# Gate sums in one bank a step, and the maxima's scores read two banks at a time

## The chip, the cores and the metric

The kernel runs on all 8 cores of one Trainium2 chip, one image a core, with no traffic between cores. The metric is the device time in microseconds (us) of the slowest core. Each core has TensorE (PE in the rows), VectorE (DVE), ScalarE (ACT), GpSimd (POOL) and a queue of DMA issues (SP). Each engine works through its own list of instructions in order and waits on semaphores. PE writes its sums into eight PSUM banks of 128 partitions by 512 float32 columns, which DVE and ACT can read and write.

## The reference

One image has 4096 tokens of 256 channels. Cut to what matters:

```python
x = x + relu(attention(ln(x)) @ Wo + bo)        # 32 channels a token, softmax over 4096 tokens
t = x.reshape(4096, 256)
# recurrence over 4096 tokens, on ln(t)
i = sigmoid(x_t @ U_i + b_i + h @ V_i);  f = ...   # f is not used
g = tanh(x_t @ U_c + b_c + h @ V_c)
o = sigmoid(x_t @ U_o + b_o + h @ V_o)
c = h * c + i * g
h = o * tanh(c)
out = t + hs
```

## The kernel before, in words

**Segments.** The recurrence is cut into 64 segments of 64 tokens that run side by side, so one step of the recurrence works on 64 columns, and every segment is warmed up over 48 tokens before its own: 112 steps in all. At the end a comparison says whether the warm-up sufficed; a slower path for the other case is not taken here. Two steps make one tile of 128 tokens, and there are 32 tiles.

**Stages.** First a stage of eight groups normalises x and makes keys, queries and values. Then the main loop runs over 32 tiles `u`, each cut into 8 slots `c`, one for each 512 keys. The recurrence trails three tiles behind (`LAG = 3`) and its first 58 steps lie in the main loop, two a tile, four slots each. The other 54 steps form the tail; from step 62 each is split in two halves of the channels.

**A slot of the main loop.** In every slot PE makes four score matmuls for the next slot (`score`, 128 columns each, two banks in turn), one matmul of 512 columns for the row maximum of the next tile (`peak`, four slots ahead), and two times four matmuls that mix the values (`mix_high`, `mix_low`). ACT takes the exponential twice (`exp_full`, `exp_high`), POOL subtracts the two (`low_weights`), DVE reduces the peak's bank to one column (`read_peak`). In the slots that the tables `WHEN` and `STEP` name, the engines do the rest of the tile: in slot 6 the maximum is turned into a row (`turn_max`), in slot 2 the normalised tokens are turned (`turn_tokens`), in slot 3 the mixed values (`turn_mix`), in slot 4 they are projected (`project_out`). On DVE the projected row is scaled in slot 4 (`attended_scaled`) and added to x in slot 5 (`attended_added`, which signals `t_ready`). `turn_max` waits for `t_ready`, since both use the bank `misc`.

**A step of the recurrence.** In its slot 2 (and 6 for the second step of a tile) PE multiplies the hidden state with the gate weights; every number is split into two 16-bit parts (`h_hi`, `h_lo`, `V_hi`, `V_lo`), so a step has 36 matmuls of 64 columns: 24 for the two gates i and g (`state_high`, `state_low`), and a slot later 12 for the output gate o (`output_products`). ACT takes the tanh of i and g (`gates`) and, two slots later, of o (`output_gate`), DVE forms the cell and hidden state (`input_gate`, `cell_sum`, `kept_hidden`, `kept_low`). The inputs' share of the gates (`input_products`, line 1168) is made for both steps of a tile at once: 42 matmuls of 128 columns.

**Banks before.** Banks 0 and 1 hold i and g of two tiles in turn, bank 2 holds o (and two areas in which DVE and ACT keep tanh and the hidden state), banks 3 and 4 the scores, bank 5 the peak, bank 6 the mix, bank 7 `misc`. With one bank for the peak, `peak(u, c)` waits until the peak before it has been read.

**Set-up inside the loop.** The weights U and V are split in tiles 0 and 1: ACT rounds them (`high_V`, `high_U`), DVE multiplies again and subtracts (`low_V`, `low_U`, lines 484 and 489).

**Halved steps.** In the tail DVE's order for the two halves is `cell_half` (i·g, then the sum with the old cell) of half 0, then of half 1, and then `high_half`, `low_half` and `kept_half`.

Of the kernel before, what the change touches and what calls it, by code (L numbers as in the profile page):

```python
# [7 lines left out]
def metaformer_layer(nc, x, Wq, bq, Wk, bk, Wv, bv, Wo, bo,  # L8
# [18 lines left out]
    P = 128  # L27
# [29 lines left out]

    LEAD = 4
    WHEN = {'copy_mix': 2, 'turn_mix': 3, 'copy_turned': 4, 'project': 4, 'attended': 4, 'stats': 6, 'roots': 7, 'norm': 9, 'turn_tokens': 10, 'high': 11, 'low': 10, 'turn_max': 6, 'row': 6, 'added': 5, 'root': 7, 'shifted': 7}
    STEP = {'state': 2, 'output': 3, 'gates': 3, 'cell': 3, 'tanh': 5, 'hidden': 5, 'inputs_o': 3, 'o_gate': 5, 'cell_sum': 4, 'hidden_lo': 5, 'state_lo': 2}  # L60
    GATE_INPUTS = ((-3, 0, 23), (-2, 23, 24), (-1, 24, 28))
# [9 lines left out]
    with ctx:  # L71
# [3 lines left out]
        def sem(name):  # L75
            return ctx.enter_context(nc.semaphore(name))

        bank = [ctx.enter_context(nc.psum_tensor(f"bank{i}", [P, 512], f32)) for i in range(8)]
# [3 lines left out]
        z_ig, z_o, score_ps, peak_ps, mix_ps, misc = bank[0:2], bank[2], bank[3:5], bank[5], bank[6], bank[7]  # L82
        z_half = (z_ig, (peak_ps, mix_ps))
# [51 lines left out]
        t_ig, t_o, t_c = sb("t_ig", [P, 2 * S]), sb("t_o", [P, KC, SEGS]), sb("t_c", [P, KC, SEGS])  # L135
# [11 lines left out]
        peaks_ready, tops_turned, tops_spread, tops_back, var_scaled, wo_ready, conv_ready, weights_ready = (  # L147
            sem("peaks_ready"), sem("tops_turned"), sem("tops_spread"), sem("tops_back"), sem("var_scaled"), sem("wo_ready"), sem("conv_ready"), sem("weights_ready"))
        V_high, U_high, edge_rows = sem("V_high"), sem("U_high"), sem("edge_rows")
# [31 lines left out]

        def wait(eng, s, value):

            if value > 0:
                eng.wait_ge(s, value)
# [39 lines left out]
        def z_gates(n):  # L225
            k = n % PER
            return z_ig[n // PER % 2][:, k * 2 * S:(k + 1) * 2 * S]

        z_tanh, z_hidden = (z_o[:, k * S:(k + 1) * S].rearrange("p (k b) -> p k b", b=SEGS) for k in (PER, PER + 1))
# [148 lines left out]
        def _(dve):  # L378
# [102 lines left out]
            def low_V(g):  # L481
                dve.wait_ge(V_high, g + 1)
                cols = slice(g * C, (g + 1) * C)
                V.scalar_tensor_tensor(V_lo[:, :, cols], V_raw[:, :, g, :], halves[g] * 0.5 * Z, V_hi[:, :, cols], ALU.mult, ALU.subtract)

            def low_U(g):
                dve.wait_ge(U_high, g + 1)
                cols = slice(g * C, (g + 1) * C)
                last = V.scalar_tensor_tensor(U_lo[:, :, cols], U_raw[:, :, g, :], U_by[:, g:g + 1], U_hi[:, :, cols], ALU.mult, ALU.subtract)
                if g == 2:  # L490
                    last.then_inc(weights_ready, 1)
# [6 lines left out]
            def recurrence_setup(u, c):  # L498

                if u == 0:  # L500
                    if c < 3:
                        state_peaks(c)
                    if c == 3:
                        spread_tops(misc, 4, 2)
                    if c == 4:
                        spans()
                    if c == 5:
                        scale_out_bias()
                        low_V(0)
# [904 lines left out]
```

## Time and profile before

| | before |
|---|---|
| three runs, median (lowest to highest) | 619.58 us (619.57 to 620.92) |
| profiled execution, its own time | 620.34 us |
| its span, slowest core (all cores) | 618.5 us (614.9 to 618.5) |
| PE, DVE, ACT, POOL busy, share of the span | 87%, 81%, 74%, 59% |
| the chain that ended last, by engine | PE 72%, DVE 14%, ACT 6%, issue 4% |
| the costliest lines of that chain | L1168 20%, L1081 11%, L527 9% |

Busy time is counted from the start of an instruction to the end of its last result. Matmuls overlap one another, so a row's duration is longer than what a matmul holds the engine: the distance between two starts tells that. The chain is followed back from the last instruction, so a line that is costly in the table but absent from the chain is hidden behind other work.

### The profile page before, as it was taken

The numbers are of one execution on the slowest core, as the hardware profiler recorded it, in microseconds if no ns is written. First come the engines' busy times: TensorE is split into PE (matmuls) and PEld (weight loads), VectorE is DVE, ScalarE is ACT, GpSimd is POOL, SyncE is SP. The second block draws the span as 40 slices with busy tenths as digits, with TensorE's granted clock in tenths as the row PEclk, the third lists the DMA queues.
The fourth block names the chain that finished last, engine by engine and source line by source line (L and its number), as shares of the span: only waits on it lengthen the run. The fifth ranks groups of instructions, "written<-read, shape, count | busy, mean of one in ns | idle before, by whom it ended". The sixth has DMA issues, their size and how long they took to land.

```text
span 618.5 us, 25879 instructions; the slowest of 8 cores (614.9 to 618.5 us)
## 1 busy us (share of the span) xinstructions
PE 538.2 (87%) x10325; PEld 465.1 (75%) x10325; DVE 504.1 (81%) x1834; ACT 456.3 (74%) x1187; POOL 367.5 (59%) x404
## 2 busy tenths in 40 slices
PE   0688565899999999999999999999987999999994
PEld 0465243688878878887887888888787899999993
DVE  3797489778888888888888888899866798888885
ACT  2599365889998998999899899989985444445442
POOL 7265454888888888888888888888884000000000
PEclk9999666899999999999999999999989999999997
DMA  7900000000000000000000000000000121111111
GB/s 153 240 7 2 2 1 0 3 3 3 4 3 2 3 4 2 4 2 3 4 3 2 4 3 3 4 2 3 3 3 3 36 55 30 33 33 30 29 28 29
DMA packets 12812, 12.03 MB, mean 19 GB/s; under 512 B 2705, under 2 KB 12690, under 8 KB 12690
## 3 DMA queue, kind: packets, MB, share of 16 engines
q1 hardware_dynamic: 12258, 10.33, 7.3%
q8 instruction: 83, 1.36, 0.9%
q14 instruction: 39, 0.32, 0.2%
q10 hardware_dynamic: 432, 0.02, 0.0%
HBM read 6.15 MB, written 4.19 MB: 17 GB/s over the span
## 4 chain that ended last, share of the span: by engine, by line
PE 72%; DVE 14%; ACT 6%; issue 4%; POOL 1%; DMA 1%; ACTq 1%; DVEq 0%; POOLq 0%
PE bank L1168 20%; PE bank L1081 11%; DVE chunk_max L527 9%; PE bank L1097 7%; PE bank L1188 7%; PE bank L1211 6%; PE bank L1233 6%; PE bank L1108 4%; PE bank L1117 3%; PE bank L1032 2%; PE bank L1133 2%; ACT g_n L879 1%; PE bank L1140 1%; PE bank L1248 1%; DMA bqk_raw<-in_L_conv_bk_dram 1%
## 5 line engine op out<-in xcount | busy, mean ns | idle before, releaser
L359 POOL TENSOR_TENSOR probs_lo<-probs,probs_hi 128x512 f16<-128x512 f32 x256 | 292.4, 1162 | 64.1 <-ACT probs_hi L901 63.1
L527 DVE TENSOR_REDUCE chunk_max<-bank 128x1 f32<-128x512 f32 x256 | 175.7, 686 | 34.7 <-PE bank L1081 31.3
L907 ACT ACTIVATE probs<-bank 128x512 f32<-128x512 f32 x256 | 152.8, 597 | 9.8 <-PE bank L1097 8.1
L901 ACT ACTIVATE probs_hi<-bank 128x512 f16<-128x512 f32 x256 | 153.4, 599 | 0.0
L1081 PE MATMUL bank<-keys,queries 128*128 128x512 f16 x256 | 102.5, 401 | 34.1 <-DVE chunk_max L527 29.9
L1168 PE MATMUL bank<-l_lo,U_hi 128*128 128x128 f16 x672 | 131.9, 220 | 0.0
L1168 PE MATMUL bank<-l_hi,U_hi 128*128 128x128 f16 x672 | 131.9, 220 | 0.0
L1168 PE MATMUL bank<-l_hi,U_lo 128*128 128x128 f16 x672 | 131.6, 220 | 0.0
L1097 PE MATMUL bank<-queries,keys 128*128 128x128 f16 x1024 | 102.3, 224 | 0.8 <-ACT probs_hi L901 0.7
L1108 PE MATMUL bank<-vals,probs_hi 128*128 128x66 f16 x1024 | 75.9, 197 | 0.0
L1168 PE MATMUL bank<-ones,bias_parts 128*128 128x128 f16 x336 | 74.0, 220 | 0.0
L1108 PEld LDWEIGHTS bank<-vals,probs_hi 128*128 128x128 f16 x1024 | 62.3, 100 | 15.3 <-issue 3.2
L1168 PEld LDWEIGHTS bank<-l_hi,U_hi 128*128 128x128 f16 x672 | 66.0, 98 | 10.0
L1168 PEld LDWEIGHTS bank<-l_lo,U_hi 128*128 128x128 f16 x672 | 66.0, 98 | 0.0
L1168 PEld LDWEIGHTS bank<-l_hi,U_lo 128*128 128x128 f16 x672 | 66.0, 98 | 0.0
L1117 PE MATMUL bank<-vals,probs_lo 128*128 128x33 f16 x1024 | 65.4, 178 | 0.1
L1097 PEld LDWEIGHTS bank<-queries,keys 128*128 128x128 f16 x1024 | 63.3, 99 | 2.7 <-ACT probs_hi L901 1.0
L1081 PEld LDWEIGHTS bank<-keys,queries 128*128 128x128 f16 x256 | 25.2, 98 | 51.7 <-DVE chunk_max L527 45.1
L937 ACT ACTIVATE t_ig<-bank 128x128 f32<-128x128 f32 x100 | 22.3, 275 | 51.1 <-PE bank L1211 51.1
L1233 PE MATMUL bank<-h_lo,V_hi 128*128 128x64 f16 x448 | 50.9, 193 | 0.0
L1233 PE MATMUL bank<-h_hi,V_hi 128*128 128x64 f16 x448 | 50.8, 193 | 0.0
L1233 PE MATMUL bank<-h_hi,V_lo 128*128 128x64 f16 x448 | 50.8, 192 | 0.0
(200 smaller groups left out, 1434.4 us busy)
## 6 DMA issues: line engine op xcount, KB each, us to landing
x_all<-in_x_dram SPq DMA_DIRECT2D x16, 256.0 KB, 9.0
out_dram<-y_out SPq DMA_DIRECT2D x64, 64.0 KB, 2.1
V_raw<-in_L_ffn_V_i_dram SPq DMA_DIRECT2D x1, 256.0 KB, 9.1
U_raw<-in_L_ffn_U_i_dram SPq DMA_DIRECT2D x1, 256.0 KB, 8.6
V_raw<-in_L_ffn_V_c_dram SPq DMA_DIRECT2D x1, 256.0 KB, 7.8
U_raw<-in_L_ffn_U_c_dram SPq DMA_DIRECT2D x1, 256.0 KB, 7.8
V_raw<-in_L_ffn_V_o_dram SPq DMA_DIRECT2D x1, 256.0 KB, 7.1
U_raw<-in_L_ffn_U_o_dram SPq DMA_DIRECT2D x1, 256.0 KB, 7.0
```

The lines of the kernel that those rows point to most:

```text
L359: pool.tensor_tensor(probs_lo[:, k % PARTS, :], probs[:, k % FULL, :], probs_hi[:, k % PARTS, :], ALU.subtract).then_inc(low_done, 1)
L527: V.tensor_reduce(chunk_max[:, c:c + 1], (peak_ps if u else first_peak_ps)[:, :], AX.X, ALU.max).then_inc(peak_read, 1)
L901: A.activation(probs_hi[:, k % PARTS, :], score_ps[k % 2][:, :], ACT.Exp, bias=LN_SHIFT, scale=score_scale).then_inc(high_done, 1)
L907: A.activation(probs[:, k % FULL, :], score_ps[k % 2][:, :], ACT.Exp, bias=LN_SHIFT, scale=score_scale).then_inc(exp_done, 1)
L1081: E.matmul((peak_ps if u else first_peak_ps)[:, :], queries[:, u * P:(u + 1) * P], keys[:, c * CH:(c + 1) * CH], start=True, stop=True).th ...
L1097: last = E.matmul(score_ps[c % 2][:, j * P:(j + 1) * P], keys[:, c * CH + j * P:c * CH + (j + 1) * P], queries[:, u * P:(u + 1) * P], star ...
L1108: last = E.matmul(mix_ps[:, 0:2 * VW], probs_hi[:, k % PARTS, part], vals[:, t, :], start=t == 0, stop=False, skip_group_check=True)
L1117: last = E.matmul(mix_ps[:, 0:VW], probs_lo[:, k % PARTS, part], vals[:, t, 0:VW], start=False, stop=t == TILES - 1, skip_group_check=True)
L1168: E.matmul(area, a, b, start=k in (0, IG) or halved and k == PRODUCTS, stop=False, skip_group_check=True)
L1188: return E.matmul(gate_area(m, j)[:, n % PER, :], w[:, c, j * P:(j + 1) * P], h[:, c, :], start=False, stop=False, skip_group_check=True)
L1211: return E.matmul(half_area(m, j)[:, n % PER, :], w[:, c, j * P:(j + 1) * P], h[:, c, :], start=False, stop=False, skip_group_check=True)
L1233: return E.matmul(gate_area(m, j)[:, n % PER, :], w[:, c, j * P:(j + 1) * P], h[:, c, :], start=False, stop=False, skip_group_check=True)
```

## The change

Banks 0 and 1 now hold a whole step each, in turn: i, g and o beside one another, 384 columns, and the areas of tanh and hidden state are in the same bank. The inputs' share is made for one step at a time: 42 matmuls of 64 columns, 14 in each of three slots (the slot before the step's first, its first and its second). All 36 matmuls of a step's state stand in one slot, and ACT takes one tanh of 384 columns in place of one of 256 and one of 128.

The bank that this frees goes to the peaks: banks 2 and 3 hold the peaks of an even and an odd slot. DVE reads both with one operation of 1024 columns, in the odd slot. A peak of an even slot waits until the pair before has been read; that of the odd slot has nothing more to wait for.

Beside this: ACT writes the scaled weights a second time, in float32 into banks 0 and 1, and DVE subtracts from there; the set-up is spread over other slots; the users of `misc` wait for one another through one helper; the halved steps form both products before both sums.

```diff
-    STEP = {'state': 2, 'output': 3, ..., 'inputs_o': 3, 'o_gate': 5, ..., 'state_lo': 2}
-    GATE_INPUTS = ((-3, 0, 23), (-2, 23, 24), (-1, 24, 28))
+    STEP = {'state': 2, ..., 'state_lo': 2, 'state_o': 2}
+    GATE_INPUTS = ((-1, 0, 14), (0, 14, 28), (1, 28, 42))
...
-        z_ig, z_o, score_ps, peak_ps, mix_ps, misc = bank[0:2], bank[2], bank[3:5], bank[5], bank[6], bank[7]
+        z_step, peak_ps, score_ps, mix_ps, misc = bank[0:2], bank[2:4], bank[4:6], bank[6], bank[7]
...
             def read_peak(u, c):
-                dve.wait_ge(peak_scored, CHUNKS * u + c + 1)
-                V.tensor_reduce(chunk_max[:, c:c + 1], (peak_ps if u else first_peak_ps)[:, :], AX.X, ALU.max).then_inc(peak_read, 1)
+                if u == 0 or c % 2:
+                    dve.wait_ge(peak_scored, CHUNKS * u + c + 1)
+                if u == 0:
+                    V.tensor_reduce(chunk_max[:, c:c + 1], first_peak_ps[:, :], AX.X, ALU.max).then_inc(peak_read, 1)
+                elif c % 2:
+                    V.tensor_reduce(chunk_max[:, c - 1:c], pair_of_banks[:, :, :], AX.XY, ALU.max).then_inc(peak_read, 2)
...
             def peak(u, c):
-                wait(pe, peak_read, CHUNKS * u + c)
-                E.matmul((peak_ps if u else first_peak_ps)[:, :], queries[:, u * P:(u + 1) * P], keys[:, c * CH:(c + 1) * CH],
+                wait(pe, peak_read, CHUNKS * u + c - (c % 2 if u else 0))
+                E.matmul(peak_bank(u, c)[:, :], queries[:, u * P:(u + 1) * P], keys[:, c * CH:(c + 1) * CH],
                          start=True, stop=True).then_inc(peak_scored, 1)
...
+            def kept_gates(n):
+                act.wait_ge(first.hc_ready, n + 1)
+                act.wait_ge(first.ig_ready, n + 1)
+                A.activation(t_all[:, :], z_step[n % 2][:, 0:3 * S], ACT.Tanh, scale=1.0 / Z).then_inc(first.ig_act, 1)
...
-                V.scalar_tensor_tensor(V_lo[:, :, cols], V_raw[:, :, g, :], halves[g] * 0.5 * Z, V_hi[:, :, cols], ALU.mult, ALU.subtract)
+                V.tensor_tensor(V_lo[:, :, cols], scaled_part(g), V_hi[:, :, cols], ALU.subtract).then_inc(low_parts_done, 1)
...
                 for k, sig, count in pair:
                     cell_half(k, sig, count)
                 for k, sig, count in pair:
+                    sum_half(k, sig, count)
+                for k, sig, count in pair:
                     high_half(k, sig, count, two_h)
```

On DVE, in slots 4 and 5 of a tile of the main loop, before (L527 reads the peak, L614 and L618 are the scaling and adding of the projected row, L708 the new hidden state):

```order
L527 TENSOR_REDUCE chunk_max<-bank5 128x1
L643 TENSOR_TENSOR two_c<-bank0,hc 128x128
L612 RECIPROCAL rsum<-bank7 128x1
L614 TENSOR_SCALAR bank7<-bank7,rsum 128x256
L527 TENSOR_REDUCE chunk_max<-bank5 128x1
L618 TENSOR_TENSOR x_all<-bank7,x_all 128x256
L708 SCALAR_TENSOR_TENSOR h_hi<-t_o,bank2 128x128
```

The same stretch now (L551 is the read of the pair, bank2 the name of both its banks):

```order
L667 TENSOR_TENSOR two_c<-bank0,hc 128x128
L636 RECIPROCAL rsum<-bank7 128x1
L638 TENSOR_SCALAR bank7<-bank7,rsum 128x256
L551 TENSOR_REDUCE chunk_max<-bank2 128x1
L642 TENSOR_TENSOR x_all<-bank7,x_all 128x256
L736 SCALAR_TENSOR_TENSOR h_hi<-t_all,bank0 128x128
```

The read of the even slot is gone, and that of the odd slot covers both banks; the adding (L642) still stands behind it.

On PE, in slots 0 to 2 of a tile before (L1097 scores, L1081 peak, L1108 and L1117 mix, L1188 state):

```order
L1097 MATMUL bank4<-queries,keys 128x128 x4
L1081 MATMUL bank5<-keys,queries 128x512
L1108 MATMUL bank6<-vals,probs_hi 128x66 x4
L1117 MATMUL bank6<-vals,probs_lo 128x33 x4
L1097 MATMUL bank3<-queries,keys 128x128 x4
L1081 MATMUL bank5<-keys,queries 128x512
...
L1188 MATMUL bank1<-h_hi,V_lo 128x64
```

From the odd slot 7 into slot 0 now (L1123 peak, L1230 the first of 14 matmuls for the inputs, L1148 and L1157 mix, L1137 scores):

```order
L1123 MATMUL bank2<-keys,queries 128x512
L1230 MATMUL bank0<-ones2,bias_parts 128x64
...
L1148 MATMUL bank6<-vals,probs_hi 128x66 x4
L1157 MATMUL bank6<-vals,probs_lo 128x33 x4
L1137 MATMUL bank5<-queries,keys 128x128 x4
L1123 MATMUL bank2<-keys,queries 128x512
```

Every slot without state matmuls now has 14 matmuls for the inputs between its peak and its mix.

## Rows read from the trace of the kernel before

**Rows 1.** Busy time by stage: stretch, length, PE, PEld, DVE, ACT, POOL, PEclk, DMA.

```profile
60.00:100.00 40.00, 22.79 (x187) 13.00 (x183) 28.66 (x63) 20.45 (x38) 19.55 (x17) 0.63 0.00 1
200.00:300.00 100.00, 94.64 (x1879) 82.03 (x1878) 86.86 (x260) 90.79 (x226) 85.55 (x91) 1.00 0.01 3
```

**Rows 2.** Instructions in order of time: start, us, engine, line; turn_max of tiles 3, 31.

```profile
118.57 0.31 PE L1089 MATMUL bank<-ident,max_cols 128*128 128x128 f32 x1
...
453.66 0.31 PE L1089 MATMUL bank<-ident,max_cols 128*128 128x128 f32 x1
```

**Rows 3.** Instructions of PE in order of time, main loop, [idle before <-releaser].

```profile
304.34 0.42 PE L1140 MATMUL bank<-ident,l_n 128*128 128x128 f32 x2
304.59 0.40 PE L1188 MATMUL bank<-h_lo,V_hi 128*128 128x64 f16 x8
...
307.49 0.60 PE L1133 MATMUL bank<-Wo_x,mix_t 66*128 66x257 f32 x2
307.93 0.29 PE L1108 MATMUL bank<-vals,probs_hi 128*128 128x66 f16 x4
...
310.25 0.30 PE L1089 MATMUL bank<-ident,max_cols 128*128 128x128 f32 x1
310.39 0.39 PE L1097 MATMUL bank<-queries,keys 128*128 128x128 f16 x4
310.61 0.38 PE L1081 MATMUL bank<-keys,queries 128*128 128x512 f16 x1
310.83 0.19 PE L1188 MATMUL bank<-h_hi,V_lo 128*128 128x64 f16 x1
...
311.53 0.22 PE L1168 MATMUL bank<-l_lo,U_hi 128*128 128x128 f16 x1
311.58 0.29 PE L1108 MATMUL bank<-vals,probs_hi 128*128 128x66 f16 x4
...
311.82 0.38 PE L1097 MATMUL bank<-queries,keys 128*128 128x128 f16 x4
...
314.44 0.39 PE L1081 MATMUL bank<-keys,queries 128*128 128x512 f16 x1 [0.33 <-DVE chunk_max L527]
```

**Rows 4.** Instructions of DVE in order of time, the same tile and the next.

```profile
309.09 0.68 DVE L527 TENSOR_REDUCE chunk_max<-bank 128x1 f32<-128x512 f32 x1
309.69 0.42 DVE L618 TENSOR_TENSOR x_all<-bank,x_all 128x256 f32<-128x256 f32 x1
...
313.69 0.69 DVE L527 TENSOR_REDUCE chunk_max<-bank 128x1 f32<-128x512 f32 x1 [0.33 <-PE bank L1081]
...
314.87 0.69 DVE L527 TENSOR_REDUCE chunk_max<-bank 128x1 f32<-128x512 f32 x1 [0.28 <-PE bank L1081]
```

**Rows 5.** Groups by line and shape, whole span: count, busy us, mean ns, idle before.

```profile
L527 DVE TENSOR_REDUCE chunk_max<-bank 128x1 f32<-128x512 f32 x256 | 175.7, 686 | 34.7 <-PE bank L1081 31.3
...
L618 DVE TENSOR_TENSOR x_all<-bank,x_all 128x256 f32<-128x256 f32 x32 | 13.3, 414 | 0.1
...
L484 DVE SCALAR_TENSOR_TENSOR V_lo<-V_raw,V_hi 128x512 f16<-128x512 f32 x3 | 3.0, 1010 | 0.1
```

**Rows 6.** Instructions of ACT and DVE in order of time, one halved step.

```profile
551.63 0.45 ACT L937 ACTIVATE t_ig<-bank 128x128 f32<-128x128 f32 x2 [0.99 <-PE bank L1211]
...
552.21 0.22 DVE L670 TENSOR_TENSOR two_c<-i_g,hc 128x64 f32<-128x64 f32 x1
...
552.60 0.22 DVE L670 TENSOR_TENSOR two_c<-i_g,hc 128x64 f32<-128x64 f32 x1
...
553.14 0.22 DVE L674 SCALAR_TENSOR_TENSOR h_hi<-t_o,t_c 128x64 f16<-128x64 f32 x1
```

**Rows 7.** Busy time by stage, around two stretches in which PE waited.

```profile
122.00:124.00 2.00, 1.33 (x22) 0.80 (x20) 1.09 (x2) 1.39 (x4) 1.90 (x4) 1.00 0.00 0
...
456.00:460.00 4.00, 2.26 (x51) 1.89 (x48) 2.14 (x7) 3.77 (x11) 3.81 (x6) 0.96 0.00 0
460.00:464.00 4.00, 4.00 (x65) 3.93 (x62) 1.98 (x5) 2.14 (x7) 2.62 (x3) 0.61 0.03 8
```

More of the change, by code:

```diff
@@ L974, in slot @@
                 for n in step_at("gates", u, c):
-                    gates(first, n, n // PER % 2)
+                    kept_gates(n)
             act.wait_ge(conv_ready, 1)
@@ L1172, in tile_columns, with kept_part, kept_inputs @@
                 return slice(a * P, (a + 1) * P)
+            def kept_part(n, j, w, c, h):
+                return E.matmul(z_step[n % 2][:, j * SEGS:(j + 1) * SEGS], w[:, c, j * P:(j + 1) * P], h[:, c, :],
+                                start=False, stop=False, skip_group_check=True)
+            def kept_inputs(n, which):
+                if n == 0:
+                    pe.wait_ge(low_parts_done, 6)
+                pe.wait_ge(l_lo_done, n // PER + 1)
+                wait(pe, first.hc_ready, n)
+                for k in which:
+                    j, part = divmod(k, PRODUCTS)
+                    w = slice(j * P, (j + 1) * P)
+                    if part == 0:
+                        a, b = bias_parts[:, w], ones2[:, 0:SEGS]
+                    else:
+                        c, part = divmod(part - 1, 3)
+                        a = (U_hi, U_hi, U_lo)[part][:, c, w]
+                        b = (l_hi, l_lo, l_hi)[part][:, c, n * SEGS:(n + 1) * SEGS]
+                    E.matmul(z_step[n % 2][:, j * SEGS:(j + 1) * SEGS], a, b, start=k == 0, stop=False, skip_group_check=True)
@@ new lines, in state_high, with state_high_output @@
+            def state_high(n):
+                pe.wait_ge(first.h_hi_ready, n + 1)
+                for j in range(4):
+                    for c in range(KC):
+                        kept_part(n, j, V_lo, c, h_hi)
+                        kept_part(n, j, V_hi, c, h_hi)
+            def state_high_output(n):
+                pe.wait_ge(first.h_hi_ready, n + 1)
+                for j in range(4, 6):
+                    for c in range(KC):
+                        kept_part(n, j, V_lo, c, h_hi)
+                        kept_part(n, j, V_hi, c, h_hi)
@@ L1174, in inputs_ig, with state_low_all @@
+            def state_low_all(n):
+                pe.wait_ge(first.h_lo_ready, n + 1)
+                for j in range(6):
+                    for c in range(KC):
+                        last = kept_part(n, j, V_hi, c, h_lo)
+                last.then_inc(first.ig_ready, 1)
             def inputs_ig(t, which=range(IG)):
-                if t == 0:
-                    pe.wait_ge(weights_ready, 1)
                 pe.wait_ge(l_lo_done, min(t, TILES - 1) + 1)
+                if t == KEPT // PER:
+                    pe.wait_ge(peak_read, CHUNKS * TILES)
@@ L1270, in slot @@
                 for n in step_at("state_lo", u, c):
[L1271 to L1273 removed]
+                    state_low_all(n)
+                for n, which in inputs_at(u, c):
+                    kept_inputs(n, which)
                 for a in token_at("turn_mix", u, c):
```

180 lines of the change are left out of this document (94 added, 86 removed).

## The prediction

> **What bounds the kernel now.** I read the page's chain first, then the busy time by stage, then PE and DVE in order of time over two tiles. The stage view [rows 1] shows the middle of the main loop with all four engines busy 86 to 95% at full clock: nobody has much to give, and a new wait has little slack to hide in. The turn of the maxima comes once a tile; its first and last row in the steady part lie 335.09 us and 28 tiles apart, so a tile takes 11.97 us [rows 2]. In order of time [rows 3] PE runs without a gap except where a peak has to wait for DVE's read of the one before: the peak at 314.44 waited 0.33 us. From a peak to DVE's read pass 0.43 us (314.44 to 314.87), from the start of a read to the next peak 0.75 (313.69 to 314.44) [rows 3, 4], so peaks follow each other at 1.18 us at best. Slots 0 and 1 have only scores, peak and mix behind a peak, some 0.68 us of PE's time, and lose 0.5 each; in the other slots PE has more to do than 1.18 us. So before, the loop is PE's own work plus two waits of 0.5.
>
> **PE's pieces** [rows 3], each from one start to the next: four scores 0.22 (310.39 to 310.61), a peak 0.22 (to 310.83), 24 state matmuls of 64 columns 0.70 (310.83 to 311.53), so 0.029 each, both mixes 0.24 (311.58 to 311.82), turning the tokens 0.25 (304.34 to 304.59), projecting 0.44 (307.49 to 307.93), turning the maximum 0.14 (310.25 to 310.39).
>
> **The gates' sums.** Twice as many input matmuls of half the columns: one of 128 columns held PE for about 0.055 us (311.53 to 311.58 is 0.05), two of 64 columns hold it 0.058. So 84 in place of 42 cost at most 0.1 us a tile. What matters is where they stand: 14 of them (0.41 us) behind the peak in slots 7, 0, 1, 3, 4 and 5. All 36 state matmuls, 1.05 us, stand in slots 2 and 6. ACT saves an operation a step, but ACT does not end the chain, so I count that at nothing; what would come late if this cover went is the next step's tanh, and it has several us.
>
> **The pair's read.** 686 ns for 512 columns and 414 for 256 [rows 5] give 1.06 ns a column, so 1024 columns take 0.69 + 0.54 = 1.23 us. The bounds are 1.09 (columns alone) and 1.38 (two reads as now). I take 1.23, as the slope comes from the same engine with the same source. DVE spares 0.15 us a pair, 0.6 a tile.
>
> But both banks are taken until this read ends, and it starts only behind the odd peak. So from each odd peak to the next even one pass 0.43 + 1.23 + 0.06 = 1.72 us, while PE has behind an odd peak only peak 0.22, inputs 0.41, mix 0.24 and scores 0.22: 1.09 us (in slots 3 and 5 a turn of 0.1 to 0.14 more). In the even slots, where the state matmuls and the projection stand, nothing on DVE is being waited for: they add to the loop instead of covering it. From even peak to odd peak:
> slot 0: 0.22 + 0.41 + 0.24 + 0.22 = 1.09;
> slot 2: 0.22 + 1.05 + 0.25 + 0.24 + 0.22 = 1.98;
> slot 4: 0.22 + 0.44 + 0.41 + 0.24 + 0.22 = 1.53;
> slot 6: 0.22 + 1.05 + 0.24 + 0.22 = 1.73; together 6.33.
> From odd to even, slots 7, 1 and 3: 3 x 1.72 = 5.16.
>
> Slot 5 is worse. DVE's adding of the projected row stands behind the read, and turn_max, which opens slot 6 on PE ahead of scores and peak, waits for the adding. From the odd peak: 0.43 to the read; 0.60 + 0.54 = 1.14 until the adding starts (309.09 to 309.69 for a read of one bank); 0.56 until turn_max starts (309.69 to 310.25); 0.14 and 0.22 for turn_max and scores: 2.49 us. Queued behind the waiting turn_max is everything of PE's slot 6, and ACT's row of the maximum behind that.
>
> The tile comes to 6.33 + 5.16 + 2.49 = 13.98. Some thirty distances rounded to 0.01 stand in it; I take 13.9, which is 1.93 more than now. The new hidden state also stands behind the reads of slots 1 and 5, but its first part is done about when the even peak is, so I add nothing. Peaks run until slot 3 of tile 30. From tile 3's turn_max that is 27 tiles (27 x 1.93 = 52); the first has no state matmuls in slot 6 yet (-1) and five slots of a 28th follow (+1): 52 us. With the read at its bounds it would be 27 x 4 x 0.14 less or more, 37 to 67.
>
> **Set-up in tiles 0 and 1.** Six low parts of 1.01 us each [rows 5] now read a PSUM operand; the nearest row is the 0.69 of a 512-column read, so -1.9 us on DVE, busy 28.66 of 40 us there [rows 1]. Six more copies on ACT are hidden by its idle half (20.45 of 40). Pairs save some reads here and add waits at a mean clock of 0.63. I take -3 us, between -8 (all savings on the path, and 12 pairs at 0.15 and their waits gone) and +4.
>
> **The tail.** DVE forms the two sums of a halved step at 552.21 and 552.60; ACT's two tanh end at 552.08 (551.63 + 0.45) [rows 6]. With both products first, the second product can start at 552.12 and both sums follow at 552.27 and 552.41: the first 0.06 later, the second 0.19 sooner. But the second half's new state, at 553.14 now, stands behind two operations of the first half that come 0.06 later, so it gains only some 0.04. Fifty steps: -2 us, between +3 (0.06 a step) and -9.5 (0.19 a step).
>
> **Sum.** The profiled execution took 620.34 us for a span of 618.5. 620.34 + 52 - 3 - 2 = 667.3; it lies 0.76 above the median of the three runs, so the forecast is 666.5 us.
>
> **Rivals.**
> 1. Faster: the read of the pair is hidden and PE's own work is the bound. PE's pieces sum to 8 x 0.68 + 84 x 0.029 + 72 x 0.029 + 0.25 + 0.44 + 0.14 and some 0.1 for turn_mix = 10.9 us a tile, 1.07 less: 620.3 - 29 - 5 - 0.8 = 586 us. For it speaks that DVE and ACT both get less to do. Against: it needs a read of 1024 columns within 1.09 - 0.43 - 0.06 = 0.60 us, less than one of 512 takes; from there on each 0.1 us of read costs 0.4 a tile. The Trainium skill (VectorE: DVE Perf Modes, Rules for kernel authors) says to save operations on DVE, not semaphores. By that rule alone the tile would lose 4 x 0.15 and the run come to 603 us; the rows show the count going down and the wait going up, and I hold the wait to decide.
> 2. Smaller: turn_max is not late, because the adding finds its place ahead. Slot 5 then costs 1.72, the tile 13.2, the run 620.3 + 33 - 5 - 0.8 = 648 us. Against it stands DVE's order.
> 3. The clock falls in part of the loop. A stretch with PE busy 2.26 of 4 us was followed by one at 0.61 of full clock, while one with 1.33 of 2 stayed full [rows 7]. Four waits of together 3 us a tile, the longest 1.3, leave PE filled to 78%. At the lower level, 1.2 GHz, the 6.33 double and the rest grows some: about 21 us a tile. A third of the tiles so: 9 x 7 more, 730 us. The Trainium skill (TensorE: Matmul & The Clock Gate, A second HAM failure mode: psum-queue depth-cycling) tells of short idles between groups that make the clock swing. By that rule the run would end there; the middle of the loop before, with gaps of 0.33, shows a clock of 1.00.
> 4. The step itself becomes the bound: with the 36 matmuls together and one tanh of 384 columns, the gates come some 0.3 us later. If that shows in both steps, the tile is 0.6 longer: 683 us. The four slots of a step last 7 us now and leave it room.
>
> **How the numbers follow.** The forecast has 0.70, with a range of its own of 646 to 688 from the read's bounds and those of set-up and tail. Rival 1 has 0.07, rival 2 0.10, rival 3 0.05, rival 4 0.05; 0.03 for gains and losses that cancel. A range of 8 in 10 that takes in rivals 2 and 4 and the ends of the unknown costs is 641 to 690. Less than 0.3% either way cannot be told from no change in this kernel. Faster by more: 0.08; within: 0.03; slower: 0.89.
>
> **What would show it.** In the profile after: turn_max 13.9 us apart; the pair's read at about 1.23 us; each even peak idle behind that read, by some 0.6 us in slots 0 and 2 and 0.4 in slot 4; turn_max idle more than 1 us behind the adding; a main loop with ACT and POOL busy near 80%; the halved steps near 2.43 us each. Wrong would be a tile at or under 12 us, a read under 1.1 us, a mean clock well under 1.00 between 130 us and 480 us, or even peaks that do not wait.

## The result and the profile after

The changed kernel takes 682.69 us (median of 4 runs, 681.15 to 686.37), the kernel before beside it 620.25 us (619.57 to 620.96): 1.0998 times as long, 95% interval 1.0964 to 1.1032. Forecast were 666.5 us, 641 to 690. The sign, the place and the mechanism came out, and the time lies inside the range, but the loss was 62 us where 46 were forecast: a third more. Run times here and below are medians that leave out two executions in which four cores showed a lower clock, 0.82 to 0.83: one of gates_alone (655.29 us) and one of the kernel before (665.21 us).

| | before | after |
|---|---|---|
| profiled execution, its own time | 620.34 us | 681.15 us |
| span, slowest core (all cores) | 618.5 us (614.9 to 618.5) | 679.0 us (669.9 to 679.0) |
| PE, DVE, ACT, POOL busy | 87%, 81%, 74%, 59% | 79%, 74%, 68%, 54% |
| start until tile 3's turn_max | 118.57 us | 115.57 us |
| from there to tile 31's turn_max | 335.09 us, 11.97 a tile | 403.54 us, 14.41 a tile |
| from there to the end | 164.8 us | 159.9 us |

The last three lines split the difference of the spans, 60.5 us: -3.0 in the set-up, +68.4 in the loop, -4.9 in the tail. Line L1129 is turn_max here, the L1089 of [rows 2]; in order of time, start and duration first:

```profile
115.57 0.30 PE L1129 MATMUL bank<-ident,max_cols 128*128 128x128 f32 x1 [1.86 <-DVE x_all L642]
...
519.11 0.30 PE L1129 MATMUL bank<-ident,max_cols 128*128 128x128 f32 x1 [1.32 <-DVE x_all L642]
```

The page's chain, by engine and by line, and the busy time of the stretch 200 to 300 us, to be laid beside [rows 1]:

```profile
PE 49%; DVE 31%; issue 10%; ACT 5%; POOL 2%; DVEq 0%; POOLq 0%; ACTq 0%
DVE chunk_max L551 22%; PE bank L1206 9%; PE bank L1213 8%; PE bank L1123 8%; PE bank L1284 5%; PE bank L1137 4%; PE bank L1306 2%; PE bank L1230 2%; PE bank L1148 2%; PE bank L1066 2%; DVE x_all L642 2%; PE bank L1129 1%; PE bank L1157 1%; PE bank L1178 1%; DVE two_c L667 1%
```

```profile
200.00:300.00 100.00, 79.61 (x1840) 69.16 (x1841) 73.75 (x186) 76.72 (x173) 70.21 (x76) 1.00 0.01 3
```

The read of the maxima's scores, 9% of the chain before, is 22% of it now. No engine is busy above 80% in the loop, at a granted clock of 1.00: everyone waits for somebody, and the clock is not the cause. Two groups of the table by line, the pair's read and the smallest operation that stands out (count, busy us, mean ns, idle before):

```profile
L551 DVE TENSOR_REDUCE chunk_max<-bank 128x1 f32<-128x1024 f32 x124 | 151.6, 1223 | 81.6 <-PE bank L1123 81.5
L562 DVE SCALAR_TENSOR_TENSOR max_cols<-neg_max,max_hi 128x1 f32<-128x1 f32 x32 | 31.4, 980 | 1.1
```

The first is as forecast (1.23 us). The second reads and writes one column and takes 0.98 us on average. Now one tile in order of time, PE's peaks and turn_max [compare rows 3]; in brackets the idle time ahead of a row and who ended it:

```profile
360.52 0.30 PE L1129 MATMUL bank<-ident,max_cols 128*128 128x128 f32 x1 [1.53 <-DVE x_all L642]
360.88 0.38 PE L1123 MATMUL bank<-keys,queries 128*128 128x512 f16 x1
362.60 0.38 PE L1123 MATMUL bank<-keys,queries 128*128 128x512 f16 x1
364.36 0.39 PE L1123 MATMUL bank<-keys,queries 128*128 128x512 f16 x1 [0.53 <-DVE chunk_max L551]
365.45 0.38 PE L1123 MATMUL bank<-keys,queries 128*128 128x512 f16 x1
367.22 0.39 PE L1123 MATMUL bank<-keys,queries 128*128 128x512 f16 x1 [0.53 <-DVE chunk_max L551]
369.19 0.38 PE L1123 MATMUL bank<-keys,queries 128*128 128x512 f16 x1
370.96 0.39 PE L1123 MATMUL bank<-keys,queries 128*128 128x512 f16 x1 [0.42 <-DVE chunk_max L551]
372.49 0.38 PE L1123 MATMUL bank<-keys,queries 128*128 128x512 f16 x1
375.03 0.30 PE L1129 MATMUL bank<-ident,max_cols 128*128 128x128 f32 x1 [1.53 <-DVE x_all L642]
375.39 0.38 PE L1123 MATMUL bank<-keys,queries 128*128 128x512 f16 x1
```

The peaks belong to slots 6, 7, 0, 1, 2, 3, 4, 5 and the next 6. From odd to even (slots 7, 1, 3) pass 1.76, 1.77 and 1.77 us; from slot 5 to slot 6, where turn_max stands between, 2.90. DVE between slots 3 and 6 of that tile [compare rows 4], and POOL's subtraction beside it:

```profile
369.68 1.23 DVE L551 TENSOR_REDUCE chunk_max<-bank 128x1 f32<-128x1024 f32 x1 [0.24 <-PE bank L1123]
...
371.27 0.15 DVE L560 TENSOR_SCALAR max_hi<-neg_max 128x1 f16<-128x1 f32 x1
371.46 1.17 DVE L562 SCALAR_TENSOR_TENSOR max_cols<-neg_max,max_hi 128x1 f32<-128x1 f32 x1
...
372.94 0.49 DVE L638 TENSOR_SCALAR bank<-bank,rsum 128x256 f32<-128x256 f32 x1
373.34 1.21 DVE L551 TENSOR_REDUCE chunk_max<-bank 128x1 f32<-128x1024 f32 x1
374.47 0.41 DVE L642 TENSOR_TENSOR x_all<-bank,x_all 128x256 f32<-128x256 f32 x1
```

```profile
371.45 1.16 POOL L377 TENSOR_TENSOR probs_lo<-probs,probs_hi 128x512 f16<-128x512 f32 x1 [2.19 <-ACT probs_hi L933]
```

The chain of slot 5 can be read off: L562 starts 0.01 us behind POOL's L377 and ends with it; what is queued behind it on DVE comes late; the read of slot 5 starts 0.85 us after its peak (372.49 to 373.34) instead of 0.48; then the adding, then turn_max, then PE's whole slot 6.

Not every core has this, though all run the same program. On this core, the slowest, L562 is held, that is, takes more than a microsecond, in 23 of the 27 tiles behind 130 us, on cores 1 and 5 in 21 and 17, on the other five in 4 at most. The same group on core 2:

```profile
L562 DVE SCALAR_TENSOR_TENSOR max_cols<-neg_max,max_hi 128x1 f32<-128x1 f32 x32 | 8.2, 255 | 1.1
```

The spans follow it: 676.2 to 679.0 us on those three cores, 669.9 to 673.6 on the five. The metric is the slowest core, so the meeting of L562 and POOL is in it.

### The profile page after: what moved, and what is told of

It is laid out like the page before. It is cut to its first block, busy times and chain, and to the rows that moved or that the text cites. A ratio compares the mean times of both kernels' runs of the same rounds, so it can differ in the third digit from the quotient of the medians.

```text
span 679.0 us, 28439 instructions; the slowest of 8 cores (669.9 to 679.0 us)
## 1 busy us (share of the span) xinstructions
PE 537.2 (79%) x11543; PEld 466.3 (69%) x11543; DVE 502.7 (74%) x1710; ACT 459.2 (68%) x1135; POOL 365.8 (54%) x404
## 4 chain that ended last, share of the span: by engine, by line
PE 49%; DVE 31%; issue 10%; ACT 5%; POOL 2%; DVEq 0%; POOLq 0%; ACTq 0%
DVE chunk_max L551 22%; PE bank L1206 9%; PE bank L1213 8%; PE bank L1123 8%; PE bank L1284 5%; PE bank L1137 4%; PE bank L1306 2%; PE bank L1230 2%; PE bank L1148 2%; PE bank L1066 2%; DVE x_all L642 2%; PE bank L1129 1%; PE bank L1157 1%; PE bank L1178 1%; DVE two_c L667 1%
## 5 line engine op out<-in xcount | busy, mean ns | idle before, releaser
L377 POOL TENSOR_TENSOR probs_lo<-probs,probs_hi 128x512 f16<-128x512 f32 x256 | 291.8, 1161 | 131.2 <-ACT probs_hi L933 130.7
L551 DVE TENSOR_REDUCE chunk_max<-bank 128x1 f32<-128x1024 f32 x124 | 151.6, 1223 | 81.6 <-PE bank L1123 81.5
L1123 PE MATMUL bank<-keys,queries 128*128 128x512 f16 x256 | 102.6, 402 | 51.6 <-DVE chunk_max L551 48.1
L1137 PE MATMUL bank<-queries,keys 128*128 128x128 f16 x1024 | 101.9, 224 | 2.0 <-ACT probs_hi L933 1.7
L1230 PE MATMUL bank<-l_lo,U_hi 128*128 128x64 f16 x696 | 84.3, 193 | 0.0
L1230 PE MATMUL bank<-l_hi,U_lo 128*128 128x64 f16 x696 | 84.3, 193 | 0.0
L1230 PE MATMUL bank<-l_hi,U_hi 128*128 128x64 f16 x696 | 84.3, 193 | 0.0
L1230 PEld LDWEIGHTS bank<-l_hi,U_hi 128*128 128x128 f16 x696 | 64.5, 98 | 18.4
L1148 PE MATMUL bank<-vals,probs_hi 128*128 128x66 f16 x1024 | 75.9, 197 | 0.9 <-ACT mix_q L943 0.9
L1123 PEld LDWEIGHTS bank<-keys,queries 128*128 128x128 f16 x256 | 25.4, 100 | 68.7 <-DVE chunk_max L551 64.8
L1230 PE MATMUL bank<-ones,bias_parts 128*128 128x64 f16 x348 | 67.3, 193 | 0.0
L1137 PEld LDWEIGHTS bank<-queries,keys 128*128 128x128 f16 x1024 | 62.3, 98 | 4.6 <-ACT probs_hi L933 2.7
L1157 PE MATMUL bank<-vals,probs_lo 128*128 128x33 f16 x1024 | 65.3, 179 | 0.0
L1230 PEld LDWEIGHTS bank<-l_hi,U_lo 128*128 128x128 f16 x696 | 64.6, 98 | 0.0
L1230 PEld LDWEIGHTS bank<-l_lo,U_hi 128*128 128x128 f16 x696 | 64.5, 98 | 0.0
L1206 PE MATMUL bank<-l_hi,U_lo 128*128 128x128 f16 x324 | 64.0, 220 | 0.0
L1206 PE MATMUL bank<-l_hi,U_hi 128*128 128x128 f16 x324 | 62.7, 220 | 0.0
L1206 PE MATMUL bank<-l_lo,U_hi 128*128 128x128 f16 x324 | 62.7, 219 | 0.0
L974 ACT ACTIVATE t_all<-bank 128x128 f32<-128x128 f32 x100 | 22.3, 275 | 58.2 <-PE bank L1284 58.2
L1148 PEld LDWEIGHTS bank<-vals,probs_hi 128*128 128x128 f16 x1024 | 54.2, 101 | 5.6 <-issue 2.7
```

What stands on the lines that cost most here:

```text
L377: pool.tensor_tensor(probs_lo[:, k % PARTS, :], probs[:, k % FULL, :], probs_hi[:, k % PARTS, :], ALU.subtract).then_inc(low_done, 1)
L551: V.tensor_reduce(chunk_max[:, c - 1:c], pair_of_banks[:, :, :], AX.XY, ALU.max).then_inc(peak_read, 2)
L1123: E.matmul(peak_bank(u, c)[:, :], queries[:, u * P:(u + 1) * P], keys[:, c * CH:(c + 1) * CH], start=True, stop=True).then_inc(peak_scored, 1)
L1137: last = E.matmul(score_ps[c % 2][:, j * P:(j + 1) * P], keys[:, c * CH + j * P:c * CH + (j + 1) * P], queries[:, u * P:(u + 1) * P], star ...
L1148: last = E.matmul(mix_ps[:, 0:2 * VW], probs_hi[:, k % PARTS, part], vals[:, t, :], start=t == 0, stop=False, skip_group_check=True)
L1157: last = E.matmul(mix_ps[:, 0:VW], probs_lo[:, k % PARTS, part], vals[:, t, 0:VW], start=False, stop=t == TILES - 1, skip_group_check=True)
```

## The experiments

Each is the kernel after (or, where said, the kernel before) with one edit. The theory to be tested, W: the loss is the wait for a bank that is given back late, once in two slots, plus in slot 5 the queue on DVE ahead of the adding; its extra size, P, is L562 held beside POOL. Rivals: the gates' sums in one bank a step are what costs (G); the common return of two banks costs whatever the read's length (L). Tiles are medians of the distance between turn_max of neighbouring tiles in the steady part, slots those between peaks, both on the slowest core of the profiled execution. Wherever each bank has its own read, the tile's maximum is again taken over all eight columns of `chunk_max` instead of every second one; the cuts leave that line out.

**gates_alone** keeps all of the change but the second bank: one bank for the peaks and a read of 512 columns in every slot.

```diff
-            return peak_ps[c % 2]
+            return peak_ps[0]
...
-                    V.tensor_reduce(chunk_max[:, c - 1:c], pair_of_banks[:, :, :], AX.XY, ALU.max).then_inc(peak_read, 2)
...
+                V.tensor_reduce(chunk_max[:, c:c + 1], peak_bank(u, c)[:, :], AX.X, ALU.max).then_inc(peak_read, 1)
...
-                wait(pe, peak_read, CHUNKS * u + c - (c % 2 if u else 0))
+                wait(pe, peak_read, CHUNKS * u + c)
```

> The changed kernel with the gates' part kept (one bank a step) and the maxima's part undone: every peak goes to the same bank again and is read by its own operation of 512 columns in its own slot. Theory W (the loss is PE's wait for a pair of banks that stays taken until the read of 1024 columns ends): the waits of 0.6 us go, a tile takes about 12.0 us (slots 7, 0, 1 at 1.18 each, slot 5 about 1.95 because turn_max still waits for the adding behind the read), the run about 612 to 616 us. Rival G (the loss is in the gates: 64-column inputs, 36 state matmuls in one slot, one tanh of 384 columns): a tile stays near 14.5 us, the run near 680 us.

Measured: 612.49 us, 0.9869 of before (0.9844 to 0.9894), tile 11.88. Everything in the change except the pair is together a gain of 8 us. G is out: the whole loss, and 8 us more, belongs to the pair's banks and to what their read moves on DVE.

**two_reads** uses both banks in turn, each with its own read, and a peak waits only for the read two slots back.

```diff
...
-                elif c % 2:
-                    V.tensor_reduce(chunk_max[:, c - 1:c], pair_of_banks[:, :, :], AX.XY, ALU.max).then_inc(peak_read, 2)
...
+                V.tensor_reduce(chunk_max[:, c:c + 1], peak_bank(u, c)[:, :], AX.X, ALU.max).then_inc(peak_read, 1)
...
-                wait(pe, peak_read, CHUNKS * u + c - (c % 2 if u else 0))
+                wait(pe, peak_read, max(CHUNKS, CHUNKS * u + c - 1) if u else c)
```

> The changed kernel with the two peak banks kept, but used in turn: each is read by its own operation of 512 columns in its own slot, and a peak waits only for the read of the peak two slots before. Theory W: no peak waits any more, PE's own pieces give 1.09, 1.09, 1.09, 1.98, 1.23, 1.53, 1.73 and slot 5 about 1.95 (turn_max behind the adding), together 11.7 us a tile and about 606 us for the run; even though DVE makes 0.6 us more of reads a tile. Rival G: near 680 us. If the count of DVE operations were what matters, it would be slower than the changed kernel.

Measured: 607.21 us, 0.9786 (0.9765 to 0.9808). Beside gates_alone the second bank is worth 5 us as soon as a read doesn't hold both. But the steady tile is 11.88, no shorter than in gates_alone: peaks in slots 7, 0 and 1 now follow each other at 1.07 to 1.08 us, without a wait, and turn_max takes the time back, waiting for the adding:

```profile
325.41 0.30 PE L1125 MATMUL bank<-ident,max_cols 128*128 128x128 f32 x1 [0.72 <-DVE x_all L638]
```

Most of the gain lies in the set-up: tile 3's turn_max starts at 111.34 us, in gates_alone at 115.17. That is 3.8 of the 6.8 us between the two spans; the rest is shared by a few irregular tiles and the tail.

**own_reads_pair_wait** leaves the pair's wait as in the kernel after, and only the read is split, each half in its own slot.

```diff
...
-                elif c % 2:
-                    V.tensor_reduce(chunk_max[:, c - 1:c], pair_of_banks[:, :, :], AX.XY, ALU.max).then_inc(peak_read, 2)
...
+                V.tensor_reduce(chunk_max[:, c:c + 1], peak_bank(u, c)[:, :], AX.X, ALU.max).then_inc(peak_read, 1)
...
```

> The kernel after, but each of the two banks is read by an operation of its own (512 columns, in its own slot); the even peak still waits until both banks are read, as in the kernel after. Theory W (the way from an odd peak to the next even one is peak to read, the whole read, 0.06): 0.48 + 0.69 + 0.06 = 1.23 us in slots 7, 1 and 3 in place of 1.77, slot 5 some 0.54 less than its 2.90; the tile 14.51 - 4 x 0.54 = 12.35 us, the run 682.7 - 28 x 2.16 = 622 us. Rival L (what costs is that both banks are given back together, whatever the read's length): the tile stays at 14.2 to 14.5, the run above 670.

Measured: 610.61 us, 0.9828 (0.9811 to 0.9845), tile 11.87, odd to even 1.17 to 1.19, slot 5 to 6 2.04. L is out: with both banks still given back together the loss is gone. It is less than expected from W by 0.5 a tile, and the rows say from what. The wait in slots 7, 1 and 3 fell by 0.60, not 0.54, since a read of 512 columns starts 0.42 us after its peak and the pair's 0.48:

```profile
320.62 0.38 PE L1119 MATMUL bank<-keys,queries 128*128 128x512 f16 x1
321.04 0.69 DVE L547 TENSOR_REDUCE chunk_max<-bank 128x1 f32<-128x512 f32 x1 [0.19 <-PE bank L1119]
321.79 0.39 PE L1119 MATMUL bank<-keys,queries 128*128 128x512 f16 x1
```

And L562 (L558 in this kernel) has another place in time, where POOL rests, and takes 0.16 us in every tile of the steady part; slot 5 falls by 0.86 instead of 0.54, and the 0.32 beyond are about the 0.35 that the hold costs it in the kernel after. Against two_reads, which gives each bank back by itself, the common return costs some 3 us of the run.

**two_late_reads** replaces the pair's read by two of 512 columns in the same place.

```diff
-                    V.tensor_reduce(chunk_max[:, c - 1:c], pair_of_banks[:, :, :], AX.XY, ALU.max).then_inc(peak_read, 2)
+                    V.tensor_reduce(chunk_max[:, c - 1:c], peak_ps[0], AX.X, ALU.max).then_inc(peak_read, 1)
+                    V.tensor_reduce(chunk_max[:, c:c + 1], peak_ps[1], AX.X, ALU.max).then_inc(peak_read, 1)
...
```

> The kernel after, but the odd slot's one read of 1024 columns is two of 512, one behind the other, both in the odd slot; the waits of the peaks are those of the kernel after. Theory W: the two take 2 x 0.69 = 1.37 us instead of 1.22, so 0.15 more in each of four waits: the tile 15.1 us, the run 682.7 + 28 x 0.6 = 699 us. Rival L: no change, 683 us. A third view (an operation over two banks is itself what hurts): faster than 683.

Measured: 681.39 us, 1.0988 (1.0966 to 1.1011): the same as the kernel after. The number is the one of L, but own_reads_pair_wait rules L out. This run was meant to make the wait longer, and the rows show why it did not:

```profile
362.81 0.38 PE L1124 MATMUL bank<-keys,queries 128*128 128x512 f16 x1
363.23 0.69 DVE L551 TENSOR_REDUCE chunk_max<-bank 128x1 f32<-128x512 f32 x1 [1.10 <-PE bank L1124]
363.83 0.68 DVE L552 TENSOR_REDUCE chunk_max<-bank 128x1 f32<-128x512 f32 x1
364.57 0.39 PE L1124 MATMUL bank<-keys,queries 128*128 128x512 f16 x1 [0.52 <-DVE chunk_max L552]
```

The second read starts 0.60 us behind the first although each lasts 0.69: the two take 1.28 together, not 1.37. From the odd peak on, 0.42 + 1.28 + 0.06 = 1.76 us here; 0.48 + 1.23 + 0.06 = 1.77 in the kernel after. So the wait in slots 7, 1 and 3 kept its size, and the run decides nothing between W and L. Only in slot 5, where DVE's queue counts, it is 0.07 longer (2.97 for 2.90). It shows something else: reading both banks in one operation instead of two saves 0.05 us of DVE and, with its later start, nothing of the way in three slots out of four.

**max_one_tensor** writes L562 with one tensor and a scalar per partition.

```diff
-                V.scalar_tensor_tensor(max_cols[:, QK + 1:QR], neg_max[:, :], 1.0 / ONE, max_hi[:, :],
-                                       ALU.mult, ALU.subtract).then_inc(max_ready, 1)
+                V.tensor_scalar(max_cols[:, QK + 1:QR], max_cols[:, QK:QK + 1], max_hi[:, :], None, ALU.subtract).then_inc(max_ready, 1)
```

> The changed kernel with the last operation of the maximum (line 562, one column) written with one tensor operand and one per-partition scalar in place of two SBUF tensors; the same value. In the changed kernel it took 1.17 us in most tiles and ended with POOL's subtraction beside it, 0.16 us in a few and in the kernel before. Theory P (an operation of DVE with two SBUF tensors that starts beside POOL's is held until POOL's ends): it takes about 0.16 us in every tile, slot 5's read starts 0.4 us sooner, a tile of 14.1 us and the run about 671 us. Rival: the operation is long for another reason (its wait, its column), and nothing changes: 682 us.

Measured: 672.37 us, 1.0843 (1.0819 to 1.0867), tile 14.15, slot 5 to 6 2.55. It starts 0.01 us behind POOL's subtraction here too, and isn't held:

```profile
379.26 0.21 DVE L562 TENSOR_SCALAR max_cols<-max_cols,max_hi 128x1 f32<-128x1 f32 x1
```

```profile
379.25 1.16 POOL L377 TENSOR_TENSOR probs_lo<-probs,probs_hi 128x512 f16<-128x512 f32 x1 [2.18 <-ACT probs_hi L932]
```

**part_first** has the same operations as the kernel after; only the one with two tensors stands ahead of the copy of the first column.

```diff
-                V.tensor_scalar(max_cols[:, QK:QK + 1], neg_max[:, :], 1.0 / ONE, None, ALU.mult)
                 V.tensor_scalar(max_hi[:, :], neg_max[:, :], 1.0 / ONE, None, ALU.mult).then_inc(m_chain, 1)
...
                 V.scalar_tensor_tensor(max_cols[:, QK + 1:QR], neg_max[:, :], 1.0 / ONE, max_hi[:, :],
-                                       ALU.mult, ALU.subtract).then_inc(max_ready, 1)
+                                       ALU.mult, ALU.subtract)
+                V.tensor_scalar(max_cols[:, QK:QK + 1], neg_max[:, :], 1.0 / ONE, None, ALU.mult).then_inc(max_ready, 1)
```

> The kernel after, with the same three small operations of the maximum in another order: the one with two SBUF tensors stands ahead of the copy of the first column instead of behind it, and so starts about 0.07 us sooner, before POOL's subtraction instead of 0.01 behind it. Theory P (of two such operations the one that starts later waits until the other has ended): it takes 0.16 us instead of 1.17, the tile is 14.15 us as with max_one_tensor, the run 673 us. Rival (the operation is slow whenever POOL works beside it, whoever was first, or the form is slow here for another reason): 1.0 us or more again, the tile 14.5, the run 682 us.

Measured: 674.92 us, 1.0876 (1.0857 to 1.0896), tile 14.15, slot 5 to 6 2.55. DVE's operation with two tensors, and POOL's subtraction in the same tile:

```profile
365.50 0.16 DVE L561 SCALAR_TENSOR_TENSOR max_cols<-neg_max,max_hi 128x1 f32<-128x1 f32 x1
```

```profile
365.55 1.16 POOL L377 TENSOR_TENSOR probs_lo<-probs,probs_hi 128x512 f16<-128x512 f32 x1 [2.19 <-ACT probs_hi L933]
```

0.05 us ahead of POOL it takes 0.16, 0.01 us behind it 1.17. That is what P says, and the rival falls: neither the form nor POOL's mere presence makes it slow, but who comes first.

The printed 0.01 us can't tell who was first, since in the kernel after L562 starts 0.00 to 0.01 us behind POOL on every core, held or not. The trace keeps nanoseconds. Over the eight cores and the 27 tiles behind 130 us none of the 79 that start 2 to 4 ns behind POOL is held, 36 of the 105 at 5 or 6 ns are, and all 32 at 7 to 10 ns. In max_one_tensor, at 3 to 13 ns, none is.

**add_ahead** puts the adding of the projected row one slot earlier.

```diff
-    WHEN = {..., 'added': 5, ...}
+    WHEN = {..., 'added': 4, ...}
```

> The changed kernel with one number changed: DVE adds the projected row in slot 4, ahead of slot 5's read of the pair, so turn_max no longer waits behind that read; the read itself starts about 0.33 us later. Theory W: from the odd peak of slot 5 to the next even one 2.5 us in place of 2.9, a tile of 14.1 us, the run about 671 us. If the late turn_max were all of slot 5's loss and the read had time, it would be 1.77 us there and the run about 652 us; if neither matters, 682 us.

Measured: 674.55 us, 1.0872 (1.0842 to 1.0902), tile 14.20, slot 5 to 6 2.59. On the slowest core the adding's new place is worth 0.31 us a tile, and no more, because the adding and now the read too stand behind L562, which is held here as well:

```profile
367.16 0.38 PE L1123 MATMUL bank<-keys,queries 128*128 128x512 f16 x1
368.70 0.30 PE L1129 MATMUL bank<-ident,max_cols 128*128 128x128 f32 x1 [0.54 <-DVE x_all L642]
369.75 0.39 PE L1123 MATMUL bank<-keys,queries 128*128 128x512 f16 x1 [0.52 <-DVE chunk_max L551]
```

```profile
366.13 1.17 DVE L562 SCALAR_TENSOR_TENSOR max_cols<-neg_max,max_hi 128x1 f32<-128x1 f32 x1
...
368.48 1.21 DVE L551 TENSOR_REDUCE chunk_max<-bank 128x1 f32<-128x1024 f32 x1
```

Turn_max waits 0.54 us instead of 1.53, but the read starts 1.32 us after its peak, and the even peak has to wait for it after all. Other cores of the same execution show what the adding's place is worth without the hold. On cores 2 and 4 L562 is held in 0 and 1 of the 27 tiles behind 130 us: slot 5 takes 1.76 to 1.77 there, the tile 13.38, and the spans are 646.0 and 651.2 us, beside 669.1 to 672.9 on the five cores that have it held in 24 tiles or more. Core 2:

```profile
364.52 0.38 PE L1123 MATMUL bank<-keys,queries 128*128 128x512 f16 x1
365.38 0.31 PE L1129 MATMUL bank<-ident,max_cols 128*128 128x128 f32 x1
366.29 0.39 PE L1123 MATMUL bank<-keys,queries 128*128 128x512 f16 x1 [0.38 <-DVE chunk_max L551]
```

```profile
363.49 0.16 DVE L562 SCALAR_TENSOR_TENSOR max_cols<-neg_max,max_hi 128x1 f32<-128x1 f32 x1
...
364.59 0.42 DVE L642 TENSOR_TENSOR x_all<-bank,x_all 128x256 f32<-128x256 f32 x1
365.01 1.22 DVE L551 TENSOR_REDUCE chunk_max<-bank 128x1 f32<-128x1024 f32 x1
```

The adding is through just before the odd peak's read, which starts 0.49 us after its peak, and turn_max waits for nothing. Without the hold slot 5 falls from 2.54 (core 2 of the kernel after) to 1.76: 0.78 us a tile, 21 over 27 tiles, and core 2's span goes from 669.9 to 646.0. So the adding's place behind the pair's read is worth more than 20 us of the loss, of which the slowest core shows 8 here.

**all_three** joins two_reads, add_ahead and max_one_tensor; **two_reads_add_ahead** leaves the last one out.

> Two banks read in turn by an operation each, a peak waiting only for the read two slots before (as in two_reads), with the adding of the projected row a slot earlier (add_ahead) and the last operation of the maximum with one tensor of SBUF (max_one_tensor). If turn_max behind the adding is what still holds the tile of two_reads at 11.88 us: some 0.4 us less a tile, 11.5, and 607.2 - 28 x 0.4 = 596 us. If PE's own work or the chain through ACT's exponentials holds it: within 2 us of 607.

> two_reads with the adding of the projected row a slot earlier, and nothing else of all_three. If the adding's place alone made all_three faster than two_reads: 596 us, tile 11.5 us. If the maximum's last operation had a part in it: 599 to 604 us.

Measured: 595.87 us, 0.9595 of before (0.9579 to 0.9611), and 596.98 us, 0.9612 (0.9595 to 0.9629); the tiles alternate between 11.49 and 11.54, and between 11.44 and 11.56. Their difference can't be told from none: the adding's place does it, and L562 has a harmless place in time here. Turn_max waits for 0.19 us where it waited for 0.72, and PE is busy to 98%:

```profile
329.44 0.30 PE L1124 MATMUL bank<-ident,max_cols 128*128 128x128 f32 x1 [0.19 <-DVE x_all L637]
```

```profile
200.00:300.00 100.00, 97.92 (x2309) 85.13 (x2306) 89.10 (x272) 92.81 (x217) 87.80 (x96) 1.00 0.02 4
```

So the change, with a read for each bank and the adding a slot earlier, makes the kernel 4% faster than before. Of the 24 us some 8 are the rest of the change (gates_alone), 5 the second bank and 10 the adding's place. Whether the adding a slot earlier would gain as much in the kernel before was not run.

**tail_alone** is the kernel before, with both products of a halved step ahead of both sums.

```diff
+            def sum_half(k, sig, count):
...
                 for k, sig, count in pair:
                     cell_half(k, sig, count)
                 for k, sig, count in pair:
+                    sum_half(k, sig, count)
+                for k, sig, count in pair:
                     high_half(k, sig, count, two_h)
```

> The kernel before with one edit: in the halved steps of the tail DVE forms both products ahead of both sums. By the 0.04 us a step of the prediction: 620.4 - 2 = 618.4 us. By the -0.07 us a step that the trace of the kernel after shows: 620.4 - 3.6 = 616.8 us, and halved steps of 2.43 us.

Measured: 616.52 us, 0.9925 (0.9909 to 0.9942), a gain of 4.2 us (3.6 to 5.6 by the interval). One halved step, ACT's first tanh and the two new states on DVE [compare rows 6]:

```profile
550.98 0.45 ACT L942 ACTIVATE t_ig<-bank 128x128 f32<-128x128 f32 x2 [1.12 <-PE bank L1216]
```

```profile
552.14 0.23 DVE L677 SCALAR_TENSOR_TENSOR h_hi<-t_o,t_c 128x64 f16<-128x64 f32 x1 [0.19 <-ACT t_c L947]
...
552.42 0.22 DVE L677 SCALAR_TENSOR_TENSOR h_hi<-t_o,t_c 128x64 f16<-128x64 f32 x1
```

From the tanh to the second half's state pass 1.44 us; in [rows 6] it is 553.14 - 551.63 = 1.51.

## Why the prediction was right in sign and short in size

- **The mechanism** held: two banks taken until one read ends, that starts only behind the odd peak. own_reads_pair_wait splits the long read and edits nothing else, and the loss goes with it; gates_alone shows that the rest of the change is a gain. own_reads_pair_wait also frees L562 by the way, but that is the smaller part: max_one_tensor frees it alone and still takes 672.37 us.
- **Even to odd**: forecast 6.33 us a tile, measured 1.72 + 1.09 + 1.98 + 1.52 = 6.31 (medians of slots 6, 0, 2, 4). The gates' matmuls cost what the pieces said. Rival 4, the step as the bound, is out: these slots would show it.
- **The pair's read**: forecast 1.23 us, measured 1.223, though the slope came from two different operations, a reduction and an adding; that they agree so well was not to be counted on. But the step ahead of it, "0.43 to the read", was taken from a read of 512 columns. The pair's starts 0.48 after the peak (362.60 to 363.08), so odd to even takes 1.77 and not 1.72: 0.15 a tile.
- **The step that failed is slot 5**, forecast 2.49, measured 2.90. Its term "0.43 to the read" supposes that DVE is free when the odd peak is done. On the slowest core DVE wasn't: L562 had been held for a microsecond. Without the hold (max_one_tensor, part_first, and cores 0, 2 and 7 of the kernel after itself) slot 5 takes 2.54 to 2.55, which is the forecast with the 0.05 of the later start. The term was 0.41 a tile too small, 0.35 of it by P. A few nanoseconds decide on which cores P strikes; had it struck none, the run would have taken some 672 us, as max_one_tensor did.
- **The tile** thus takes 6.31 + 5.31 + 2.90 = 14.52; forecast were 13.98, of which I took 13.9. Those 0.08 of rounding stood on no row and went the wrong way. 0.6 a tile over 27 tiles is the 16 us that the loop's +52 lacked against +68.4.
- **The set-up** came out as forecast: -3.0 us, the low parts of the weights at 0.68 us as the nearest row said. The exact -3.0 is luck, since the cores reach tile 3's turn_max over some 3 us in either kernel; their medians differ by 2.8.
- **The tail** was forecast at -2, as 0.04 a step; a step gained 0.07, and the tail of the kernel after 4.9 us. The gain stayed within the bounds given (+3 to -9.5). From the first halved step's tanh to the last one's the trace after is 3.2 us shorter; 1.5 of the rest lie ahead of the halved steps and 0.3 behind them, which no run explains.
- **Rival 1** had as its price a read of under 0.60 us; nothing came near. The Trainium skill's rule that stood beside it (VectorE: DVE Perf Modes, Rules for kernel authors: save operations, not semaphores) was costed at 0.15 us a pair. two_late_reads puts the saved operation at 0.05 on DVE, and on the way to the next peak at nothing in three slots and 0.07 in slot 5. Here the measurement decides against the rule: what mattered was when a bank came free.
- **Rival 2** (the adding ahead) did not happen, as DVE's order stood against it; add_ahead makes it happen. Where L562 isn't held, its numbers come out, 1.77 for 1.72 in slot 5 and a tile of 13.38 for 13.2; on the slowest core the hold, which the rival had left out as well, makes slot 5 2.59. **Rival 3** is out: PEclk is 1.00 from 130 to 480 us with PE busy to about 80%.

What the profile before could have told: DVE's one-column operation and POOL's subtraction stood in its trace 0.43 us apart, in the tile of [rows 4]:

```profile
307.57 0.16 DVE L538 SCALAR_TENSOR_TENSOR max_cols<-neg_max,max_hi 128x1 f32<-128x1 f32 x1
```

```profile
308.00 1.16 POOL L359 TENSOR_TENSOR probs_lo<-probs,probs_hi 128x512 f16<-128x512 f32 x1 [0.94 <-ACT probs_hi L901]
```

The change moves the one against the other. Both operands of DVE's operation are SBUF tensors. The Trainium skill (SBUF — State Buffer, Who interferes with whom) says that a DVE instruction with two SBUF inputs contends with a GpSimd instruction that reads SBUF, and that the one to issue second is blocked until the first is done. The runs agree: 0.16 us ahead of POOL, 1.17 behind it, 0.21 in the form with one tensor; by the recorded starts the turn lies 5 to 6 ns behind POOL's. By that rule a hold of L562, which costs slot 5 0.35 us here, was a case to keep in the sum, though the prediction could not have told a meeting to a few nanoseconds.

## What to carry to other kernels

Before two reads are joined into one over two buffers, count from the last fill to the next one that needs a buffer: delay to the read, the whole read, release. Two short reads back to back cost DVE 0.05 us more than the long one here and gain nothing by themselves. Each in its own slot, they leave only a short read behind the last fill: 610.6 in place of 682.7 us, some 10 of these 72 by the hold that goes with the long read. Giving the first buffer back a slot earlier on top of that was worth 3 us. Look for what stands behind the long read on its engine as well: the same adding, a slot earlier, gave 8 us on the slowest core of the bad version, some 21 on a core without the hold, and 10 in the good version. And where a small operation with two SBUF tensors shares the time with POOL, write it with a scalar operand or put it where POOL rests; in the table by line its mean against its size gives it away, and so does a difference of that mean between cores.

## What the runs showed of the hardware

- A DVE operation of one column with two SBUF tensors took 1.17 us when it started 7 to 10 ns behind a POOL subtraction, 0.16 us at 2 to 4 ns behind or 0.05 us ahead, and 0.21 us behind one in the form with a scalar operand. In the kernel after that was 0.35 us of each tile in which it was held, 10 us of the slowest core's time, and on five of the eight cores next to nothing.
- Two DVE reads of 512 PSUM columns in a row start 0.60 us apart though each row lasts 0.69.
- A read over two banks starts 0.48 us after the matmul it waits for, a read of one bank 0.42. Why, no run tells.
